# A latent-attention stage: where the next batch is prepared, and products without a reader ahead of the first batch

## The diff under test

The places of the next batch's preparation within the running batch's groups are set anew: statistics a group before the running batch, `xt` in its first group, queries in the second, keys in the third, values in the fourth, each at step 3, and its readers (high half, low half) at the steps behind, each with a place of its own. A place may now lie in group -1, so VectorE and GpSimd begin their lists six steps earlier. Before and between the products of the first batch's preparation TensorE gets 10, 6, 4, 4 and 24 products of 512 columns in bank 0 that nothing reads.

```diff
@@ -1003,8 +1003,12 @@
                 B_O, B_PREP = 6, 7
                 QRING, KRING = 3, 4
                 C_AT = 1
-                XT_AT, XL_AT, Q_AT, K_AT, V_AT = (1, 2), (1, 3), (1, 4), (1, 5), (2, 0)
-                QL_AT, KL_AT, VL_AT = (1, 5), (2, 0), (2, 1)
+                STATS_AT, RSTD_AT = [(-1, 0), (-1, 1), (-1, 2), (-1, 3)], (-1, 4)
+                NORM_AT = [((-1, 5), (0, 1)), ((0, 0), (2,)), ((0, 1), (3,))]
+                XT_AT, XE_AT, XH_AT, XL_AT = (0, 3), (0, 4), (0, 5), (1, 0)
+                Q_AT, QH_AT, QL_AT = (1, 3), (1, 4), (1, 5)
+                K_AT, KH_AT, KL_AT = (2, 3), (2, 4), (2, 5)
+                V_AT, VL_AT = (3, 3), (3, 4)
                 T_LAG = UN + 2
                 PV_LAG = {0: T_LAG + 4, 1: T_LAG + 5, 3: T_LAG + 5, 2: T_LAG + 7}
                 YT_LAG, Y_LAG = T_LAG + 8, T_LAG + 9
@@ -1012,9 +1016,8 @@
 
                 def batch_at(m, at):
 
-                    G, r = divmod(m, UN)
-                    b = G // GROUPS + 1
-                    return b if b < NB and (G % GROUPS, r) == at else None
+                    b, rest = divmod(m - UN * at[0] - at[1], UN * GROUPS)
+                    return b + 1 if rest == 0 and 1 <= b + 1 < NB else None
 
                 def group_at(m, lag):
 
@@ -1215,11 +1218,21 @@
                                 last = pe.transpose(BK[B_O][:, t * P:(t + 1) * P], OTL[:, t * P:(t + 1) * P], ident)
                             last.then_inc(S["y_in"], 1)
 
+                        def warm_up(count):
+
+                            for _ in range(count):
+                                nc.tensor.matmul(BK[0][:, :], identb[:, :], bandb[:, :], start=True, stop=True)
+
+                        warm_up(10)
                         xt(0)
                         pe.wait_ge(S["fold_in"], 16)
+                        warm_up(6)
                         queries(0)
+                        warm_up(4)
                         keys(0)
+                        warm_up(4)
                         values(0)
+                        warm_up(24)
                         for m in range(STEPS):
                             G, r = divmod(m, UN)
                             if r == C_AT and 1 <= G <= ALLG:
@@ -1301,14 +1314,14 @@
                             g = group_at(m, YT_LAG)
                             if g is not None:
                                 turn_out(g)
-                            if batch_at(m, QL_AT):
-                                high_q(batch_at(m, QL_AT))
-                            if batch_at(m, KL_AT):
-                                high_k(batch_at(m, KL_AT))
+                            if batch_at(m, QH_AT):
+                                high_q(batch_at(m, QH_AT))
+                            if batch_at(m, KH_AT):
+                                high_k(batch_at(m, KH_AT))
                             if 0 <= m - T_LAG < ALLU:
                                 softmax_exp(m - T_LAG)
-                            if batch_at(m, XT_AT):
-                                high_x(batch_at(m, XT_AT))
+                            if batch_at(m, XH_AT):
+                                high_x(batch_at(m, XH_AT))
 
                     @block.vector
                     def _(dve):
@@ -1380,17 +1393,18 @@
                         low_x(0)
                         low_rows(0, 0, "qh_ok", "ql_ok")
                         low_rows(0, 1, "kh_ok", "kl_ok")
-                        for m in range(STEPS):
+                        for m in range(-UN, STEPS):
                             G, r = divmod(m, UN)
-                            b = G // GROUPS + 1
-                            if b < NB and G % GROUPS == 0 and r < NT:
-                                norm_stats(dve, S, b * NT + r)
-                            if b < NB and (G % GROUPS, r) in ((0, 5), (1, 0), (1, 1)):
-                                t = ((0, 5), (1, 0), (1, 1)).index((G % GROUPS, r))
-                                if t == 0 and b >= 2:
-                                    dve.wait_ge(S["xt_in"], b - 1)
-                                for tt in ((0, 1), (2,), (3,))[t]:
-                                    norm_apply(dve, S, b * NT + tt, U[:, b % 2, tt, :])
+                            for t in range(NT):
+                                if batch_at(m, STATS_AT[t]):
+                                    norm_stats(dve, S, batch_at(m, STATS_AT[t]) * NT + t)
+                            for when, tiles in NORM_AT:
+                                b = batch_at(m, when)
+                                if b:
+                                    if b >= 2:
+                                        dve.wait_ge(S["xt_in"], b - 1)
+                                    for t in tiles:
+                                        norm_apply(dve, S, b * NT + t, U[:, b % 2, t, :])
                             g = group_at(m, Y_LAG)
                             if g is not None:
                                 result(g)
@@ -1402,10 +1416,10 @@
                                 low_rows(batch_at(m, KL_AT), 1, "kh_ok", "kl_ok")
                             if r == C_AT and 1 <= G <= ALLG:
                                 add_max(G - 1)
-                            if m < ALLU:
+                            if 0 <= m < ALLU:
                                 maxima(m)
-                            if batch_at(m, XT_AT):
-                                xt(batch_at(m, XT_AT))
+                            if batch_at(m, XE_AT):
+                                xt(batch_at(m, XE_AT))
 
                     @block.gpsimd
                     def _(pool):
@@ -1423,10 +1437,9 @@
                         nc.gpsimd.memset(NM[:, :, :, :], 0.0).then_inc(S["nm_zero"], 1)
                         nc.gpsimd.memset(VL[:, :, :, :, DG:DG + 1], 1.0)
                         nc.gpsimd.memset(VL[:, :, :, :, DG + 1:32], 0.0).then_inc(S["preset"], 1)
-                        for m in range(STEPS):
-                            G, r = divmod(m, UN)
-                            if r == 4 and G % GROUPS == 0 and G // GROUPS + 1 < NB:
-                                norm_rstd(pool, S, G // GROUPS + 1)
+                        for m in range(-UN, STEPS):
+                            if batch_at(m, RSTD_AT):
+                                norm_rstd(pool, S, batch_at(m, RSTD_AT))
                             g = group_at(m, Y_LAG)
                             if g is not None:
                                 add_result(g)
```

## What the kernel has to compute

```python
x = x + 0.5 * ffn(layernorm(x))
x = x + latent_attention(layernorm(x))
x = x + 0.5 * ffn(layernorm(x))

def latent_attention(x, W_dq, W_uq, W_dkv, W_uk, W_uv, W_o):
    k_eff = (W_dq.T @ W_uq.T @ W_uk).reshape(nh, hs, n_kvl)
    v_eff = transpose((W_uv.T @ W_o.T).reshape(n_kvl, nh, hs), (1, 0, 2))
    c_kv = x @ W_dkv.T
    q = (x @ W_dq.T @ W_uq.T).reshape(B, T, nh, hs)
    q_lat = einsum('bqhd,hdl->bhql', q, k_eff)
    attn = softmax(where(causal, einsum('bhql,bkl->bhqk', q_lat, c_kv) / sqrt(hs), -inf))
    y_lat = einsum('bhqk,bkl->bhql', attn, c_kv)
    return einsum('bhql,hld->bqhd', y_lat, v_eff).reshape(B, T, C)
```

## The kernel as it stood

| | before |
|---|---|
| time, median of 3 | 2128.74 us (2127.33 to 2135.77) |
| profiled execution, its own time | 2122.78 us |
| its span in the trace | 2121.0 us |
| TensorE busy | 1736.2 us (82%) |
| VectorE busy | 1348.0 us (64%) |
| ScalarE busy | 919.9 us (43%) |
| GpSimd busy | 798.0 us (38%) |
| mean granted clock of TensorE | 0.919 |

### Profiler output for the unedited kernel

The page is one execution under the profiler, slowest core; times in us unless marked ns, Lnnn a source line. Parts: engine busy times, 40 slices in busy tenths (PEclk is TensorE's granted clock), DMA queues, the critical chain, the costliest instruction groups (busy, mean ns, idle before and its releaser), DMA issues. The chain is left out here.

```text
span 2121.0 us, 47780 instructions
## 1 busy us (share of the span) xinstructions
PE 1736.2 (82%) x19706; PEld 1007.3 (47%) x19770; DVE 1348.0 (64%) x2021; ACT 919.9 (43%) x1455; POOL 798.0 (38%) x561
## 2 busy tenths in 40 slices
PE   3578788999889985688888996678888888888886
PEld 2345455555555543344444553344544555555543
DVE  3677667676656753466666664577766667666752
ACT  1235444545544542144444444234444554544532
POOL 2454445555455531000000001444445555545540
PEclk9789999999999998589899898789999999999998
DMA  4333444434454340322122120243444534455441
GB/s 137 46 66 64 78 70 73 82 69 74 77 77 85 64 79 19 119 70 71 55 70 70 57 69 1 38 73 64 69 73 72 87 64 74 69 86 87 85 75 39
DMA packets 82762, 148.55 MB, mean 70 GB/s; under 512 B 15039, under 2 KB 25715, under 8 KB 80371
## 3 DMA queue, kind: packets, MB, share of 16 engines
q1 hardware_dynamic: 81771, 142.81, 36.4%
q10 hardware_dynamic: 776, 2.68, 0.3%
HBM read 66.00 MB, written 16.52 MB: 39 GB/s over the span
## 5 line engine op out<-in xcount | busy, mean ns | idle before, releaser
L951 POOL TENSOR_TENSOR QK<-QK,RB 128x1024 f32<-128x1024 f32 x128 | 303.2, 2369 | 436.5 <-DMA RB<-RN 436.0
L791 DVE SCALAR_TENSOR_TENSOR TP<-banks,cols,tab 128x1024 f32<-128x1024 f32 x256 | 321.1, 1276 | 98.7 <-PE banks L455 85.4
L1275 ACT ACTIVATE PTL<-banks 128x1024 f32<-128x1024 f32 (+1 forms) x192 | 166.4, 881 | 243.1 <-PE banks L1192 243.1
L945 POOL TENSOR_TENSOR QK<-TP 128x512 f32<-128x512 f32 x128 | 164.6, 1286 | 274.4 <-DVE TP L791 208.3
L1350 DVE TENSOR_REDUCE NM<-banks 128x2 f32<-128x1024 f32 (+3 forms) x256 | 203.0, 820 | 97.5 <-PE banks L1161 96.3
L647 ACT ACTIVATE SQ<-banks 128x512 f32<-128x512 f32 x128 | 76.6, 598 | 279.7 <-PE banks L455 279.7
L814 DVE TRANSPOSE_TENSOR_REDUCE MX<-banks 128x16 f32<-128x512 f32 x256 | 160.3, 682 | 57.4 <-PE banks L492 57.4
L832 DVE TENSOR_TENSOR OT<-banks,OT 128x512 f32<-128x512 f32 x128 | 85.4, 688 | 161.7 <-DMA OT<-sums_d 144.4
L455 PE MATMUL banks<-HTH,wqkv_h 128*128 128x512 f32 x256 | 128.4, 502 | 64.4 <-POOL HTL L937 39.4
L946 POOL TENSOR_TENSOR QK<-TP 128x512 f32<-128x512 f32 x128 | 165.4, 1292 | 0.0
L675 ACT ACTIVATE PT<-banks 128x512 f32<-128x512 f32 x256 | 132.2, 602 | 50.3 <-PE banks L506 50.3
(11 more groups left out here) (179 smaller groups left out, 3449.9 us busy)
## 6 DMA issues: line engine op xcount, KB each, us to landing
RB<-RN SPq DMA_DIRECT2D x512, 64.0 KB, 4.0
OT<-sums_d SPq DMA_DIRECT2D x128, 256.0 KB, 4.0
V<-V SPq DMA_DIRECT2D x32, 512.0 KB, 6.0
V<-V SPq DMA_DIRECT2D x32, 384.0 KB, 6.9
RB<-vars_d SPq DMA_DIRECT2D x32, 256.0 KB, 3.2
rows_d<-HIGH SPq DMA_DIRECT2D x32, 256.0 KB, 2.9
QS<-rows_d SPq DMA_DIRECT2D x32, 256.0 KB, 2.7
KS<-rows_d SPq DMA_DIRECT2D x32, 256.0 KB, 2.9
```

The source lines that it names most:

```text
L791: nc.vector.scalar_tensor_tensor(out=TP[:, o:o + 2, :], in0=BK[4 + z][:, :].unsqueeze(1).to_broadcast([P, 2, T]), scalar=q, in1=tab[:, e, ...
L945: nc.gpsimd.tensor_tensor(QK[:, m, 0, :], TP[:, 2, :], TP[:, 1, :], ALU.subtract)
L951: nc.gpsimd.tensor_tensor(QK[:, m, :, :], QK[:, m, :, :], RB[:, m, :].unsqueeze(1).to_broadcast([P, 2, T]), ALU.mult).then_inc(S["nr_ok"], 1)
L1275: nc.scalar.activation(PTL[:, G % 2, h0:h0 + 2, f * T:f * T + WIDTH_T[f]], PAIR[at_t(m) % RING][:, :, 0:WIDTH_T[f]], ACT.Exp).then_inc(S[" ...
```

## Forecast, written ahead of the run

TensorE was taken to set the pace in the latent-attention stage. Saving 8.5 us in each of six batches (51 us) plus 11 us at the start gave 62 us, hence 2067 us, range 2046 to 2096.

## Measured

Faster: a run takes 3.3% less time than it did.

| | before | after |
|---|---|---|
| time, median | 2126.1 us (10 runs) | 2057.08 us (10 runs, 2048.28 to 2063.71) |
| ratio | | 0.9669, 95% interval 0.9646 to 0.9691 |
| profiled execution, its span | 2122.78, 2121.0 us | 2052.56, 2050.8 us |
| mean granted clock of TensorE | 0.919 | 0.946 |
| TensorE busy | 1736.2 us | 1712.8 us |

The kernel is faster by 3.3%, some 69 us; 2067 us were predicted, with 2046 to 2096 as the range. TensorE does more products and yet is busy for less time, because fewer of them run at the low clock.

What follows compares the result with a forecast made beforehand.

Steps and rivals of the forecast that it cites:

- TensorE sets the pace, a quiet group takes 10.5 us: Latent-attention stage: TensorE fills nearly all of each quiet group of six steps, which repeats after 10.5 us.
- 8.5 us per batch, 51 in all: Preparation of each next batch: 8.5 of 9.6 us lost would be saved, six times, 51 us.
- The loss per batch, read as 9.6 us: Preparation of the next batch: some 9.6 us lost to waits at the shared bank and the lower clock behind them.
- The gap of 56.1 us: Values' products of successive batches start 56.1 us apart, where four quiet groups would take 42.0.
- the preparation's own products: Products preparing the next batch: they stay and explain about 4.5 us of the gap, partly estimated.
- The low clock is a consequence of the waits: Around a preparation: the clock falls behind the shared-bank waits of 4.3 us a batch, 0.76 over 21.7 us.
- 11 us at the start: First two groups: added products raise the clock before the scores, so about 31 us become some 20.
- The way to a slower kernel: Every batch: late keys' rows stop TensorE, added products run at low clock; near 2142 us, chance of slower 0.03.

## Review

### Why the prediction was right, and which terms were mis-sized

The main cause is TensorE's waiting in one shared bank. Before the change it stood idle three times per batch, 5.1 us in all (0.7, 2.0 and 2.4), until VectorE had made a low half: the first time for an input of the queries' products, the other two for the bank's last reader. With these waits its granted clock fell to 0.50, the lower of its two levels (1.2 and 2.4 GHz), for 10 to 17 us. With every use of the bank some steps apart the period per batch went from 55.0 to 45.46 us. A run that kept the old places and filled those waits with products that nothing reads had a period of 50.9 us at a clock of 1.00 throughout. So 4.1 us a batch came from the clock and 5.4 from the waits. The new places without the added products kept the period of 45.5 us and took 58 us off the stage (464.6 to 406.7); the added products took off 11.7 to 12.9 more in the traces, and 11.2 us in the times of two kernels run side by side.

- *TensorE sets the pace, a quiet group takes 10.5 us.* Right. Four such groups are 42.0 us, and the new period is 45.46.
- *8.5 us per batch, 51 in all.* Right in kind, a little small: from the fifth group on the stage lost 54.8 us, and the period fell by 9.5. The loss per batch, read as 9.6 us, came out nearly exactly, but by two errors that cancel. The gap of 56.1 us that it was read from is one of the longer ones; the mean is 55.0. And the preparation's own products were put at 4.5 us, an estimate around the values' 2.05 us, but that duration was already one at the low clock: the values take 1.11 us now, and all of the preparation adds 3.5 us (45.46 less 42.0). What made the sum small is the step from 9.6 to 8.5, taken without a reason: the whole loss went. A duration taken from the rows to be removed carries their clock with it.
- *The low clock is a consequence of the waits.* Right, and shown by the filled waits. The split was off: it counted 4.3 us of waits, without the queries' 0.7, and left 5.3 to the clock, where the runs gave 5.4 and 4.1. The Trainium skill says in "TensorE: Matmul & The Clock Gate", section "HAM oscillation — how this bites in real kernels", that idle gaps in a kernel's steady loop throw TensorE back to half rate again and again. The trace agrees, though its waits are shorter than those of that section's kernel: the clock was at 0.50 at 946 us, behind waits of 0.70 and 1.98 us.
- *11 us at the start: with the clock up when the scores start, the first two groups would take some 20 us instead of 31.* The size held, but by luck; the mechanism didn't. The first two groups went from 30.6 to 18.8 us, yet the clock was up for only the first 3 us of them: it was full when the scores began, at 858.5 us, fell at about 861 and came back near 881. In the new places without the added products, with the clock at 0.50 until about 905 us, the two groups took 19.9 us. So nearly all of that gain came from the new places, which take the keys' and values' products and their waits out of these groups. What the added products brought lies elsewhere: 4.1 us before the first scores, which the sum didn't have, 1.2 in the first two groups, and 7.6 in the third and fourth (24.8 us, and 32.4 without them), where the clock was back some 24 us earlier. Nine more products in the last idle stretch before the scores didn't keep the clock up: it fell some 7 us behind the first scores, among three waits of 0.49, 0.68 and 1.00 us for row maxima. How long it stays low differs from run to run: in a second execution of the changed kernel from about 867 to 894 us. What would hold it up there wasn't tried.
- *The way to a slower kernel: keys' rows arriving late, products at the low clock.* Neither happened. From 880 to 1160 us TensorE's products waited 8.5 us in all, for maxima and for ScalarE's copies, and never for a transfer. 23 of the last 24 products took 5.34 us, at the full clock, and ended 1.78 us before the first keys' rows came.

### What to carry to other kernels

Where several producers and readers take turns in one bank, count for each turn the wait of the producer and, behind it, the stretch at the low clock: here the second cost nearly as much as the first, 4.1 and 5.4 us a batch. To tell the two apart, fill the waits with work that nothing reads: what goes is the clock, what stays is the wait. Work that only keeps the clock up pays where it fills a wait that can't be moved, and a first group with gaps of its own takes part of it back. And where one change does two things, run each alone before crediting either: here the gain that was forecast for the added products in the first two groups came from the new places.

### What the runs showed of the hardware that was not expected

Part of the 4.1 us before the first scores doesn't come from TensorE's clock. VectorE's four normalisations of the first batch, and the fill of a constant row behind them, met GpSimd's work at its own tiles. In the kernel before two of the four took 4.35 and 3.75 us, one over the other in time; tile U from 844 to 847 us, durations min/median/max in ns, and then GpSimd's long fill from the timeline:

```profile
L315 DVE TENSOR_SCALAR U<-X,mv,rstd x2: 3752/4051/4350, 843.1 to 843.7; 128x128 f32<-128x128 f32 x2
```

```profile
844.73 2.61 POOL L1425 MEMSET VL<- 128x2944 f32 x1
```

With 33 products in place of 24 behind the first values all four were quick, but the copy into the constant row took 4.02 us instead of some 0.4; tile U, and then the timeline of that kernel:

```profile
L315 DVE TENSOR_SCALAR U<-X,mv,rstd x4: 341/342/346, 843.2 to 844.0; 128x128 f32<-128x128 f32 x4
```

```profile
844.76 4.02 DVE L1391 COPY LAST<-cst 128x512 f32<-128x512 f32 x1
...
845.89 2.60 POOL L1439 MEMSET VL<- 128x2944 f32 x1
```

The slow operations end, in either case, just after GpSimd's long fill does: the two normalisations at about 847.4 behind a fill that ends at 847.34, the copy at 848.78 behind one that ends at 848.49. The Trainium skill, in "SBUF — State Buffer", section "Who interferes with whom", says that copies and operations with a scalar can take a port pair of VectorE that GpSimd uses too, and that the second to come is held for the whole of the other's instruction. The rows agree that VectorE is held, 0.34 us alone and over 4 us beside GpSimd, and go further: it was held across several of GpSimd's operations in a row. That GpSimd is the cause is read from these times; no run took its work away. Which operation is hit went with the time at which the folded weights landed, since GpSimd's work waits for them. From the issue of that transfer to ScalarE's first use of it 2.35 to 2.5 us passed in the three traces without the added products, all with the slow normalisations, and 3.0 to 3.9 us in those with them. Why the landing differs wasn't tried.
